# Local attention in two 64-query halves of 128 keys, with two buffers for the rotated parts

## The diff under test

Scores are made in halves of 64 queries by 128 keys, one PSUM bank for each set of four heads; the exponentials are written back in place in PSUM, and one operation for a bank normalises four heads into SBUF. The probabilities are turned in two groups through one bank. A second carried buffer holds values, and the rotated parts have two buffers. Keys are projected and rotated ahead of queries, the keys' rotation ahead of the copy of the turned queries, the queries' rotation behind the maxima. The inverse norms stand between the two halves' exponentials. VectorE in place of SyncE raises the counted semaphores at the start. The diff, cut to its core:

```diff
-KEYS = WIN + TILE
+KEYS = 2 * WIN
-        ra = carve(1 * NE, 2 * INNER)
+        ra = [carve(1 * NE, 2 * INNER), carve(4 * NE, 2 * INNER)]
-        def scores_of(h):
-            o = (place(h) // 2) * CH + (place(h) % 2) * KEYS
-            return PS[:, o:o + KEYS]
+        def scores_of(j):
+            return bank(j).rearrange("p (g k) -> p g k", k=KEYS)
# SyncE
-            for s in counted:
-                sp.sem_inc(s, START)
# GpSimd
                 def attend(t, u, off, left):
+                    if left >= 2:
+                        add_k(t + 2, u)
+                        halve_squares(t + 2)
                     if left >= 1:
                         keep_window(t + 1, 1 - u)
                     if left >= 2:
-                        halve_squares(t + 2)
-                        add_k(t + 2)
-                        scale_k(t + 2)
+                        scale_k(t + 2, u)
...
# ScalarE
-                    for h in range(j, H, 2):
-                        ins = A.activation(pr[:, h // 2, j * KEYS:(j + 1) * KEYS], scores_of(h), ACT.Exp,
-                                           bias=nmx[:, place(h):place(h) + 1], accum_out=rsum[:, place(h):place(h) + 1])
+                    for g in range(H // 2):
+                        o = 4 * j + g
+                        ins = A.activation(scores_of(j)[:, g, :], scores_of(j)[:, g, :], ACT.Exp,
+                                           bias=nmx[:, o:o + 1], accum_out=rsum[:, o:o + 1])
...
                 def attend(t, u, off, left):
+                    if left >= 2:
+                        squares_q(t + 2)
                     copy_pT(t)
...
                         copy_kT(t + 1, 1 - u)
                     if left >= 2:
-                        squares(t + 2)
+                        squares_k(t + 2)
                     if left >= 1:
                         shifted_v(t + 1, off + TILE)
                         exps(t + 1, 0)
+                    if left >= 2:
+                        inv_norms(t + 2)
+                    if left >= 1:
                         exps(t + 1, 1)
                     copy_oT(t)
...
-                    if left >= 2:
-                        inv_norms(t + 2)
# TensorE
-                    for h in range(H):
-                        j = h % 2
-                        rows = slice(DH * j, DH * j + DH)
-                        ins = add(scores_of(h), qT[rows, h // 2, :], keys_of(kT[rows, u, h // 2, :], j))
+                    for g in range(H // 2):
+                        for i in range(2):
+                            for j in range(2):
+                                rows, own = slice(DH * j, DH * j + DH), slice(WIN * i, WIN * i + WIN)
+                                ins = add(scores_of(j)[own, g, :], qT[rows, g, own], kT[rows, u, g, WIN * i:WIN * i + KEYS])
...
+                        for i, v in enumerate((vw, v2)):
+                            for j in range(2):
+                                h, o = 2 * g + j, g * P + WIN * i
+                                ins = mm(bank(6)[DH * j:DH * j + DH, o:o + WIN], v[:, u, h * DH:(h + 1) * DH],
+                                         pT[:, 4 * j + g, WIN * i:WIN * i + WIN])
...
                 def attend(t, u, off, left):
-                    turn_p(t)
+                    turn_p(t, 0)
+                    if left >= 1:
+                        turn_qk(t + 1, 1 - u)
+                    turn_p(t, 1)
...
                     if left >= 1:
-                        turn_qk(t + 1)
                         masks(t + 1, mask_bf)
                         scores(t + 1, 1 - u)
                     weigh_v(t, u)
# VectorE
+            for s in [xT_ps, xT_done] + [s for s in counted if s is not xT_ps and s is not xT_done]:
+                dve.sem_inc(s, START)
...
-                    for h in range(j, H, 2):
-                        p_h = pr[:, h // 2, j * KEYS:(j + 1) * KEYS]
-                        ins = V.tensor_scalar(p_h, p_h, rinv[:, place(h):place(h) + 1], None, ALU.mult)
-                    ins.then_inc(pn_ready, 1)
+                    p_j = pr[:, 4 * j:4 * j + 4, :]
+                    V.tensor_tensor(p_j, scores_of(j), rinv[:, 4 * j:4 * j + 4].unsqueeze(2).to_broadcast([P, H // 2, KEYS]),
+                                    ALU.mult).then_inc(pn_ready, 1)
...
                 def attend(t, u, off, left):
+                    if left >= 2:
+                        rotate_k(t + 2, u, t + (2 - base))
+                    if left >= 1:
+                        copy_qT(t + 1)
                     copy_pT(t)
...
-                        copy_qT(t + 1)
-                    if left >= 2:
-                        rotate(t + 2, t + (2 - base))
-                    if left >= 1:
                         maxima(t + 1, 0)
                         maxima(t + 1, 1)
                     if left >= 2:
-                        add_parts(t + 2)
                         sum_squares(t + 2)
+                        guard_squares(t + 2)
+                        rotate_q(t + 2, u, t + (2 - base))
                     if left >= 1:
                         inverses(t + 1, 0)
+                        normalise(t + 1, 0)
                     if left >= 2:
-                        guard_squares(t + 2)
+                        add_parts(t + 2, u)
                     if left >= 1:
-                        normalise(t + 1, 0)
                         inverses(t + 1, 1)
                         normalise(t + 1, 1)
                     if left >= 2:
-                        scale_q(t + 2)
+                        scale_q(t + 2, u)
                     residual(t, off)
```

More of the change, by code:

```diff
@@ L803, in _, with squares_q, squares_k @@
                 base = NT * l
-                def squares(t, b=4):
+                def squares_q(t, b=4):
                     act.wait_ge(qk2_ps, t + (START + 1))
                     act.wait_ge(sssum_ready, t + START)
-                    A.activation(sq2[:, INNER:2 * INNER], bank(b + 1), ACT.Square).then_inc(sqk_ready, 1)
-                    act.wait_ge(rot0_ready, t + (START + 1))
-                    A.activation(sq2[:, 0:INNER], bank(b), ACT.Square).then_inc(sq2_ready, 1)
+                    A.activation(sq2[:, 0:INNER], bank(b), ACT.Square).then_inc(sqq_ready, 1)
+                def squares_k(t, b=4):
+                    act.wait_ge(rotk0_ready, t + (START + 1))
+                    A.activation(sq2[:, INNER:2 * INNER], bank(b + 1), ACT.Square).then_inc(sq2_ready, 1)
                 def copy_v(t, u):
                     act.wait_ge(v2_ps, t + (START + 1))
-                    act.wait_ge(vw_ready, t + (START - 1))
+                    act.wait_ge(vh_ready, t + (START - 1))
                     A.copy(v2[:, u, :], bank(7)).then_inc(v2_ready, 1)
@@ L827, in copy_kT @@
                     act.wait_ge(qkT_ps, t + (START + 1))
-                    A.copy(kT[:, u, :, WIN:KEYS], bank(7).rearrange("p (a b) -> p a b", a=H // 2)).then_inc(kT_ready, 1)
+                    A.copy(kT[:, u, :, WIN:WIN + TILE], bank(7).rearrange("p (a b) -> p a b", a=H // 2)).then_inc(kT_ready, 1)
                 def exps(t, j):
                     act.wait_ge(max_ready, 2 * t + (START + j + 1))
-                    for h in range(j, H, 2):
-                        ins = A.activation(pr[:, h // 2, j * KEYS:(j + 1) * KEYS], scores_of(h), ACT.Exp,
-                                           bias=nmx[:, place(h):place(h) + 1], accum_out=rsum[:, place(h):place(h) + 1])
+                    for g in range(H // 2):
+                        o = 4 * j + g
+                        ins = A.activation(scores_of(j)[:, g, :], scores_of(j)[:, g, :], ACT.Exp,
+                                           bias=nmx[:, o:o + 1], accum_out=rsum[:, o:o + 1])
                     ins.then_inc(p_ready, 1)
                 def copy_pT(t):
[L840 to L843, removed]
+                    act.wait_ge(pT_ps, 2 * t + (START + 1))
+                    A.copy(pT[:, 0:H // 2, :], bank(2).rearrange("p (a b) -> p a b", b=TILE)).then_inc(pT_ready, 1)
                 def copy_oT(t):
@@ L877, in _ @@
                     scaled_z(1)
-                    squares(base)
+                    squares_q(base)
+                    squares_k(base)
                     shifted(base + 2, 0, 2 * TILE)
@@ L890, in _ @@
                     mid_inv_std(4, 3)
-                    squares(base + 1)
+                    squares_q(base + 1)
+                    squares_k(base + 1)
                     scaled_z(3)
@@ L955, in _ @@
                     if l < LAYERS - 1 and i == 9:
-                        squares(base + NT, 2)
+                        squares_q(base + NT, 2)
+                        squares_k(base + NT, 2)
                     act.wait_ge(up_ps, START + k + 1)
@@ L1254, in project_qk @@
                     pe.wait_ge(sq2_ready, t + START)
-                    mm(bank(b), hc[:, u, :], wqkv_s[:, layer, 0:INNER]).then_inc(q2_ps, 1)
-                    pe.wait_ge(rot1_ready, t + START)
```

(94 more changed lines are left out.)

126 lines of the change are left out of this document (56 added, 70 removed).

## The program it belongs to

```
WINDOW = 64; QK_SCALE = 8.0            # HEADS = 8, DIM_HEAD = 64, n = 2048
h = shift_token(x)                     # upper half of the columns from the token before
q, k, v = split(h @ wqkv)              # to heads: (b, 8, n, 64)
q = l2norm(q) * qs; k = l2norm(k) * ksc
q, k = rotary_xpos(q, k)               # q*cos*scale + rotate_half(q)*sin*scale, k likewise / scale
bq = q.reshape(b, h, w, 64, d) * QK_SCALE
bk, bv = look_around(bk), look_around(bv)      # 128 keys: the window before and its own
sim = einsum('bhwid,bhwjd->bhwij', bq, bk)
mask = (i < j) | (i > j + WINDOW) | (j == -1)
attn = softmax(where(mask, -max, sim))
o = einsum('bhwij,bhwjd->bhwid', attn, bv)
x = x + o @ wo
x = x + ffn(layer_norm(shift_token(x)))        # gelu-gated
```

## The kernel as it stood

| what | value |
|---|---|
| time, median of 3 runs | 952.29 us |
| time of the profiled execution | 955.47 us (span 953.7 us) |
| mean granted TensorE clock | 0.958 |
| PE busy | 805.8 us (84%) |
| DVE (VectorE) busy | 757.2 us (79%) |
| ACT (ScalarE) busy | 574.5 us (60%) |
| POOL (GpSimd) busy | 487.5 us (51%) |

### Profiler output for the unedited kernel

The page is one execution under the profiler, slowest core; times in us unless marked ns, Lnnn a source line. Parts: engine busy times, 40 slices in busy tenths (PEclk is TensorE's granted clock), DMA queues, the critical chain, the costliest instruction groups (busy, mean ns, idle before and its releaser), DMA issues.

```text
span 953.7 us, 17250 instructions
## 1 busy us (share of the span) xinstructions
PE 805.8 (84%) x4950; PEld 518.9 (54%) x4950; DVE 757.2 (79%) x2827; ACT 574.5 (60%) x1440; POOL 487.5 (51%) x376
## 2 busy tenths in 40 slices
PE   4767877878778787779879999999898999999887
PEld 2523555545555555447547666666435667666633
DVE  0839899999999999954559999997247999999533
ACT  3665555545555555453567777876634887777642
POOL 4002577777777777777134555553324555555100
PEclk9677899999999999999989999999998999999999
DMA  6700000000000000000000000000000000000001
GB/s 186 230 4 0 1 2 1 0 0 0 0 0 0 0 0 0 1 1 1 1 0 2 0 0 0 0 0 2 0 1 2 1 0 0 0 0 1 1 1 44
DMA packets 17691, 11.56 MB, mean 12 GB/s; under 512 B 6082, under 2 KB 16748, under 8 KB 17516
## 3 DMA queue, kind: packets, MB, share of 16 engines
q1 hardware_dynamic: 15932, 11.02, 3.7%
q10 hardware_dynamic: 1712, 0.01, 0.1%
HBM read 9.98 MB, written 1.05 MB: 12 GB/s over the span
## 4 chain that ended last, share of the span: by engine, by line
PE 40%; DVE 26%; ACT 18%; issue 13%; DVEq 1%; DMA 1%; SPq 0%; POOL 0%; ACTq 0%
PE PS L975 29%; DVE arena L1658 13%; ACT arena L834 8%; PE PS L1305 5%; ACT arena L711 4%; PE PS L979 4%; DVE nmx L1812 3%; DVE arena L1780 2%; DVE cand L1640 2%; PE PS L1272 2%; ACT arena L847 1%; DVE PS L1644 1%; DVE arena L1782 1%; DVE arena L1829 1%; DVE arena L1779 1%
## 5 line engine op out<-in xcount | busy, mean ns | idle before, releaser
L711 ACT COPY arena<-PS 128x512 f32<-128x512 f32 x256 | 131.7, 599 | 134.8 <-PE PS L975 134.8
L453 POOL TENSOR_TENSOR arena<-arena 128x1024 f32<-128x1024 f32 x64 | 151.0, 2359 | 111.6 <-DVE arena L1658 111.6
L975 PE MATMUL PS<-ZA,ZB 64*128 64x512 f32 x512 | 131.1, 627 | 75.0 <-DVE arena L1658 54.6
L1658 DVE SCALAR_TENSOR_TENSOR arena<-PS,thr,arena 128x1024 f32<-128x1024 f32 x128 | 158.5, 1279 | 22.1 <-ACT arena L711 19.4
L834 ACT ACTIVATE arena<-PS,nmx 128x192 f32<-128x192 f32 x256 | 103.7, 431 | 32.2 <-DVE nmx L1812 32.1
L975 PEld LDWEIGHTS PS<-ZA,ZB 64*128 64x128 f32 x512 | 50.4, 189 | 116.1 <-issue 116.1
L528 POOL TENSOR_TENSOR arena<-arena,rr 128x512 f32<-128x512 f32 x32 | 52.5, 1639 | 92.5 <-ACT rr L824 92.5
L522 POOL TENSOR_TENSOR arena<-arena 128x512 f32<-128x512 f32 x64 | 64.0, 1000 | 54.5 <-ACT arena L811 52.0
L453 POOL TENSOR_TENSOR rotL<-arena 128x1024 f32<-128x1024 f32 x32 | 75.5, 2360 | 2.8
L1829 DVE TENSOR_SCALAR arena<-arena,rinv 128x192 f32<-128x192 f32 x256 | 68.0, 329 | 1.1
L979 PE MATMUL PS<-arena 128*64 128x128 f32 (+1 forms) x768 | 67.7, 278 | 0.0
(11 more groups left out here) (224 smaller groups left out, 1862.9 us busy)
## 6 DMA issues: line engine op xcount, KB each, us to landing
rot_s<-in_rotary SPq DMA_DIRECT2D x1, 2048.0 KB
wqkv_s<-in_L_ffn_wqkv SPq DMA_DIRECT2D x1, 1536.0 KB
x_tok<-in_L_attn_x SPq DMA_DIRECT2D x4, 256.0 KB, 3.8
rotL<-in_L_ffn_wq SPq DMA_DIRECT2D x1, 1024.0 KB, 7.7
out<-x_tok SPq DMA_DIRECT2D x4, 256.0 KB, 2.3
wmod_s<-in_L_wmod SPq DMA_DIRECT2D x2, 384.0 KB, 5.5
w_s<-in_L_ffn_w SPq DMA_DIRECT2D x1, 682.0 KB
arena<-in_L_ffn_expert_down SPq DMA_DIRECT2D x1, 512.0 KB, 9.3
```

Source lines behind the costliest of these rows:

```text
L453: nc.gpsimd.tensor_tensor(out, a, b, ALU.add).then_inc(added_ready, 1)
L711: A.copy(head_s[2 * p + j][:, n * CH:(n + 1) * CH], bank(2 * j + n)).then_inc(pair_ready, 1)
L975: return nc.tensor.matmul(o, w, m, start=start, stop=stop)
L1658: V.scalar_tensor_tensor(out=head_s[h], in0=PS[:, 2 * j * CH:2 * (j + 1) * CH], scalar=thr[:, u, h:h + 1], in1=head_s[h], op0=ALU.is_ge, o ...
```

## Measured

Run time went down by 4.6%.

The kernel after takes 908.62 us (median of 4 runs, 906.14 to 911.37) against 952.73 us of before beside it: a ratio of 0.9538, 95% interval 0.9502 to 0.9575.

A forecast was written before the change was run, and what follows sets the result against it. A ring of waits in the local attention, 10.91 us a tile, was taken to bound; it and TensorE's work fall to near 10.2. 0.7 us over some 30 tiles (about 21) plus about 6 at the start: 926 us, range 908 to 945.

The forecast's parts named there:

- the start: At the first load: VectorE raises the counted semaphores instead of SyncE, whose counts held it until 9.10 us; about 6 us gained.
- The ring: Local attention, 10.91 us a tile: queries' copy, rotation, first maxima, eight exponentials, output copy, output projection, turns follow in a cycle.
- The change shortens nearly every link.: Score rows fall from 192 to 128 columns: exponentials lose about 0.4 us, each maximum about 0.3, normalisations become two of about 0.7.
- The scores: Directly ahead of the maxima: twice as many quarter-array matmuls, about 1.7 us exposed, from 1.57 us in the timeline.
- the feared slow side of 965 us: TensorE's score matmuls not overlapping in fours: about 11.5 us a tile, about 965 us; any slower result had chance 0.04.
- The inverse norms: On ScalarE between the two halves' exponentials: a wait of 0.5 us added to the ring.
- The tile: One local-attention tile of 128 tokens: about 10.2 us, 0.7 us less, over some 30 tiles about 21 us.
- the ring's sum: Local attention: shorter links set against added waits were to leave the cycle near 10.2 us a tile, 0.7 us less.
- half of the rotation: On VectorE: about 1.3 us leaves the stretch ahead of the maxima.
- the turns and normalisations: In each tile: four of twelve turns go, and eight normalisations of 0.32 us become two operations of about 0.7 us.
- TensorE's own work: TensorE's work in a local-attention tile, put near 10.2 us, the same as the chain of waits.

## Afterwards

### Why the prediction was right in its direction, and where its sum was wrong

The kernel became faster, 952.73 to 908.62 us, by 44 us where 26 were forecast; the time lies at the very edge of the range of 908 to 945. That it lies inside is partly luck, as two errors offset each other: the attention's tiles gave 38 us where 21 were forecast, the start 1 us or less where 6 were.

**The main cause.** The shape and the order of the work gain together what neither gained by itself: the 64-by-128 halves in the old order (but with the keys still turned ahead of the queries) took 953.5 us, the new order with rows of 192 took 1004.7 us, both together 908.6 us. A tile falls from 10.99 to 9.86 us, and the gain lies between the copy of the turned queries and the first maxima (3.15 to 1.97 us); the time from there to the output projection falls from 4.84 to 4.62 us, and that from the projection to the next copy grows from 3.00 to 3.27. The halves shorten the work from the maxima to the output projection (4.84 to 4.25 us in the old order), but send both turns of the probabilities through one bank, where TensorE waits 0.68 us a tile for ScalarE's copy. The new order takes that back by turning keys and queries between them (undoing this alone: 929.1 us), takes the queries' half of the rotation out of the way from the turned queries to the maxima (undoing it alone: 919.4 us; the keys' half now stands ahead of the copy of the turned queries), and brings the inverse norms early enough for the scaling (undoing it alone: 918.9 us). The order in turn depends on the halves: with wide rows VectorE waited 2.44 us a tile for masks and scores, with halves 0.69. Why is read from the timeline and not shown by a run: with wide rows the scores lie in banks that the turned probabilities pass through, so the masks waited 1.17 us for VectorE's copy out of such a bank, and masks and scores came wholly behind that copy. No run changed the banks alone.

**The ring.** The forecast followed the chain of waits: copy of the turned queries, rotation, maxima, exponentials, output copy and projection, turns. That held for the old kernel. In the new one a link differs: TensorE began the output projection straight behind its projection of the queries, which had waited 0.62 us for VectorE's rotation. Moving VectorE's 1.66 us sum of rotated parts out of GpSimd's way in the old kernel made it 0.69 us and left the time at 951.8 us: VectorE's fullness was not the limit of the old tile.

**"The change shortens nearly every link."** The sizes were near: an exponential 431 to 333 ns (0.8 us of overlapping busy time in eight; from the first exponential to the copy of the output 3.18 us became 2.86 with the halves in the old order, 0.3 us on the ring where 0.4 was forecast), a maximum 944 to 686 ns, a normalisation 0.69 us. As the source of the gain this step fails: the halves in the old order moved nothing.

**The scores.** The sum put 1.7 us of exposed scores ahead of the maxima. This term was too high: 32 quarter-array matmuls took 1.10 us where 16 wider ones had taken 1.57, and the maxima began 1.4 us behind the copy of the turned queries. For half of that VectorE copies probabilities, while the scores start, and it waited only 0.69 us. This also answers the feared slow side of 965 us, quarter-array matmuls that do not overlap. One of them lasts 0.274 us in the profile, so 32 sum to 8.8 us and still fit into 1.10 us: they overlap. Eight matmuls of the whole array by 128 columns, those of the output projection, took 1.16 us, so four quarter-array ones passed in about the time of one. The Trainium skill, TensorEngine Tiling (Array Packing), section Tiling Modes, says that the array splits into four independent 64×64 tiles that load weights and multiply in parallel; the trace agrees.

**The inverse norms.** They were counted as 0.5 us lost between the halves' exponentials. The sign of this step was wrong. Between the exponentials they did take 0.36 us of ScalarE, but the projection of the queries covered it: taking them out gave the ring 0.03 us. Put back behind the copy of the values they cost 10.3 us more, since the scaling of the keys on GpSimd waited 3.29 us for them; the turns then waited 0.28 us for it, and VectorE's scaling, now beside GpSimd's, took 1.05 us in place of 0.68.

**The tile.** About 10.2 us was forecast and 9.86 us measured, from a mean of 10.99 us: 1.13 us less, where 0.7 was forecast. Over both layers the loops gave 38 us, not 21. The step that failed is the ring's sum. The terms that it priced (0.4 and 0.3 us off for exponentials and maximum, 1.3 off for half of the rotation, 1.7 on for the scores, 0.5 on for the norms) come to 0.2 us more and not to 0.7 less, so 0.9 us was left to the turns and normalisations, which had no price on the ring. The runs showed 0.3, 0.3 and 1.3 us off, 1.4 on for the scores, nearly 0.4 on for norms and queries' projection together, and about 1.0 off for the turns (the stretch from projection to copy, without the 1.27 us of the keys' rotation, against its 3.00 before): 1.1 us less. TensorE's own work, which was also put near 10.2 us a tile, fell further: it was busy for 84.1 of 87.3 us in a stretch of the old loop and for 68.0 of 77.5 us in one of the new, about 8.6 us a tile.

**The start.** Six us were to come from the counts leaving SyncE. The first load did move from 9.10 to 0.81 us, but the first expert multiplication only from 83.7 to 82.4; over the three kernels with the counts on SyncE it began at 82.2 to 83.7 us, over the five with them on VectorE at 82.0 to 82.8. So about 1 us or less arrived. The chain of waits of the changed kernel shows where it went: the last small column loads, issued by ScalarE, landed 7.6 us after their issue, at 14.8 us; in the old kernel, with no large load under way, they took 2.2 us. The Trainium skill, DMA: Bandwidth & Descriptors, section Issuing engines are not separate DMA queues, says that transfers started from different engines share the same 16 DMA engines and interleave; the trace agrees, as the large loads were now under way beside the small ones. Of the 3.5 us still left there, TensorE's 24 matmuls for the modulation gave back 2.4 (5.25 against 2.81 us). Loading the small columns first was not tried.

### What to carry to other kernels

Cut the repeating ring into stretches between a few fixed starts, and read for each part of a change which stretch it shortens and which it lengthens; adding up shorter links misses what a shared buffer puts between them. A change of shape and a change of order can each be worth nothing, or less, and much together, so an order is to be judged with the shape that it was made for. An operation that delays one engine's work, as the inverse norms did, may still be best placed early if what waits for it sits on the ring.

### What was not expected of the hardware

- VectorE's sum of two SBUF operands of 128x512 took 1.66 us beside GpSimd's adds and 0.68 to 0.69 us where nothing of GpSimd ran beside it. GpSimd's scaling by the norms took a mean of 1.70 us in the old kernel, beside VectorE's scaling, and 1.04 us in the new one, where it ran beside VectorE's rotation out of PSUM.
- With the first load 8.3 us earlier, TensorE's 24 small matmuls near 15 us took 5.25 us against 2.81 us near 19 us in the kernel before. The granted clock was 1.00 between 10 and 20 us in both profiles, the upper of its two levels (1.2 and 2.4 GHz). The larger matmuls of that time were slow too, those of 128x512 that centre the input with a mean of 1.09 us against 0.59 (between 8 and 24 us). What made them slow stays open.
